# Self attention and ternary layer: order of ring places, place of the sums of sizes, engine of the binary weights' sums

### Which function is being tuned?

```python
# self attention (x: 64x256 per core, 16 heads of 16)
x = x + pe
q, k, v = x @ wq + bq, x @ wk + bk, x @ wv + bv          # split into heads
attn = softmax(q @ k.T / sqrt(16)); out = (attn @ v) @ wo + bo
h = out + x; return (h - mu) * rsqrt(var + eps) * gamma + beta
...
# ternary MLP, 256 -> 1024 -> 1024 -> 1024 -> 256
h = silu(x @ w1.T * s1) * (x @ w2.T * s2)
h = gelu(h @ h1.T * sh1); h = gelu(h @ h2.T * sh2)
return h @ w3.T * s3
...
# binary weights, two matrices of 256x1024 values
def _binarize(w):
    alpha = mean(abs(w), axis=1, keepdims=True)
    bw = alpha * sign(w)
    return w + (bw - w)          # both sums are computed
```

### What was edited?

The place in the ring that a new unit takes is no longer that of the unit ten before. Released units are sorted by the last reader: the two units of the binary weights stand in that order behind the ternary layer's units 4 and 8. TensorE's first sums of sizes come after the scores, and the second ones after the two products for the soft keys; ScalarE takes the second sizes later. The two elementwise sums of each binary weight run on VectorE inside the ternary layer, in place of GpSimd. The filler products ahead of the ternary layer's transposes are taken out.

```diff
 class Stream:
+        released = iter(sorted(range(len(widths)), key=lambda u: (held.get(u, u), u)))
         for u in range(len(widths)):
             fresh = u < SLOTS or second + SLOTS <= u < second + SLOTS + MORE_SLOTS
-            before = None if fresh else u - (SLOTS if u < second + SLOTS else SLOTS + MORE_SLOTS)
+            before = None if fresh else next(released)
...
 class SelfAttention: tensor
-        env.binary_weights.tensor_means(pe, 0)
         pe.wait_ge(self.q_ready, 1)
         pe.wait_ge(self.kbd_ready, GROUPS)
...
         last.then_inc(self.scores_done, 1)
-        env.binary_weights.tensor_means(pe, 1)
+        env.binary_weights.tensor_means(pe, 0)
         pe.wait_ge(self.probs_ready, 1)
...
         for u in range(2):
             env.soft_keys.tensor(pe, u)
+        env.binary_weights.tensor_means(pe, 1)
 SelfAttention: scalar
-        env.binary_weights.scalar_size(act, 1)
         act.wait_ge(self.shifted, 1)
...
         nc.scalar.copy(self.oT[:].rearrange("p g n -> p (g n)"), ps[:, 1, 0:GROUPS * S]).then_inc(self.o_ready, 1)
+        env.binary_weights.scalar_size(act, 1)
         for u in range(2):
             env.soft_keys.scalar(act, u)
 SelfAttention: gpsimd
         self.env.norm.root(pool)
-        self.env.binary_weights.gpsimd_change(pool, 0)
         self.env.norm.root(pool)
 class TernaryMlp: tensor
-        env.norm.tensor(pe, self.n, idle_bank=4)
+        env.norm.tensor(pe, self.n)
 TernaryMlp: gpsimd
         self.env.norm.root(pool)
-        weights.gpsimd_changed(pool, 0)
-        weights.gpsimd_change(pool, 1)
-        weights.gpsimd_changed(pool, 1)
 TernaryMlp: vector
         env.binary_weights.vector_signed(dve, 1)
         for i in range(2):
+            env.binary_weights.vector_changed(dve, i)
             dve.wait_ge(self.hidden_done, 4 * (i + 1))
 class BinaryWeights
-    def gpsimd_change(self, pool, i): ...
-    def gpsimd_changed(self, pool, i): ...
+    def vector_changed(self, dve, i):
+        self.env.stream.ready(dve, self.unit + i)
+        dve.wait_ge(self.signed, KD + i)
+        self.nc.vector.tensor_tensor(self.w[:, i], self.w[:, i], self.raw(i), ALU.subtract).then_inc(self.change_ready, 1)
+        dve.wait_ge(self.change_ready, i + 1)
+        self.nc.vector.tensor_tensor(self.w[:, i], self.raw(i), self.w[:, i], ALU.add).then_inc(self.w_ready, 1)
 build
+        binary, ternary = first_unit(BinaryWeights), first_unit(TernaryMlp)
-        env.stream = Stream(nc, env, keep, widths, ins["stream"], sum(k.UNITS for k in ORDER[:STAGES[1][0]]))
+        env.stream = Stream(nc, env, keep, widths, ins["stream"], sum(k.UNITS for k in ORDER[:STAGES[1][0]]),
+                            {binary: ternary + 5, binary + 1: ternary + 9})
```

More of the change, by code:

```diff
@@ L79, with __init__ @@
 class Stream:
-    def __init__(self, nc, env, mem, widths, source, second):
+    def __init__(self, nc, env, mem, widths, source, second, held):
         self.nc, self.widths, self.source = nc, widths, source
@@ L1496, in gpsimd @@
     def gpsimd(self, pool, step):
-        weights = self.env.binary_weights
         self.env.norm.root(pool)
-        weights.gpsimd_changed(pool, 0)
-        weights.gpsimd_change(pool, 1)
-        weights.gpsimd_changed(pool, 1)
     def vector(self, dve, step):
@@ L2695, in build @@
                                 "stored"))
-        env.stream = Stream(nc, env, keep, widths, ins["stream"], sum(k.UNITS for k in ORDER[:STAGES[1][0]]))
+        first_unit = lambda kind: sum(k.UNITS for k in ORDER[:ORDER.index(kind)])
+        binary, ternary = first_unit(BinaryWeights), first_unit(TernaryMlp)
+        env.stream = Stream(nc, env, keep, widths, ins["stream"], sum(k.UNITS for k in ORDER[:STAGES[1][0]]),
+                            {binary: ternary + 5, binary + 1: ternary + 9})
         env.act_chain, env.pool_chain, env.dve_chain = (Chain(None, signal(n)) for n in ("act_step", "pool_step", "dve_step"))
```

### What did one profiled run look like?

How to read it: one execution, slowest core, us unless ns; L and a number is a source line. 1 busy time by engine, 2 the same in 40 slices (tenths; PEclk the granted TensorE clock), 3 DMA queues, 4 the chain that set the end, 5 groups by cost and what they waited for, 6 DMA issues and landing times. The chain is left out here.

```text
span 489.2 us, 6893 instructions; the slowest of 8 cores (480.2 to 489.2 us)
## 1 busy us (share of the span) xinstructions
PE 424.2 (87%) x2822; PEld 264.3 (54%) x2822; DVE 203.2 (42%) x409; ACT 166.6 (34%) x291; POOL 109.0 (22%) x78
## 2 busy tenths in 40 slices
PE   2989999968999888989889669688897998998996
PEld 0643599966656564856655223236554565364353
DVE  0249137997512036365325650023312553455710
ACT  0236626463723143664232411012122542333211
POOL 0014326697330128200000617000000000310000
PEclk9979977888999999999978979999989998989999
DMA  8992040101999993500059951996400002580720
GB/s 229 345 346 78 14 161 0 44 0 58 258 358 329 340 332 100 173 1 1 1 167 295 310 141 29 316 295 281 171 0 1 1 2 87 161 356 1 235 88 5
DMA packets 12191, 74.76 MB, mean 153 GB/s; under 512 B 1408, under 2 KB 1792, under 8 KB 4608
## 3 DMA queue, kind: packets, MB, share of 16 engines
q1 hardware_dynamic: 12016, 74.19, 46.3%
q10 hardware_dynamic: 144, 0.13, 0.1%
HBM read 74.25 MB, written 0.07 MB: 152 GB/s over the span
## 5 line engine op out<-in xcount | busy, mean ns | idle before, releaser
L192 POOL TENSOR_TENSOR ln_rstd<-ln_mv,half_less 64x1 f32<-64x1 f32 x15 | 8.2, 545 | 219.2 <-DVE ln_mv L185 219.2
L139 PE MATMUL psum<-lk_weights_high,lk_xnT_part 128*128 128x256 f32 x128 | 40.3, 315 | 2.1 <-ACT lat_v L1002 1.7
L1021 POOL TENSOR_TENSOR lk_roots<-lk_sizes,half_less 128x8 f32<-128x8 f32 x16 | 30.2, 1887 | 40.0 <-DVE lk_sizes L1037 39.9
L140 PE MATMUL psum<-lk_weights_part,lk_xnT_part 128*128 128x256 f32 x128 | 38.3, 299 | 0.0
L141 PE MATMUL psum<-lk_weights_high,ctxT_part 128*128 128x256 f32 x128 | 38.1, 297 | 0.0
L150 PE MATMUL psum<-weight_ring,hT 128*64 128x512 f32 (+2 forms) x152 | 33.9, 576 | 0.4 <-DVE hT L209 0.4
L139 PEld LDWEIGHTS psum<-lk_weights_high,lk_xnT_part 128*128 128x128 f32 x128 | 26.5, 207 | 5.6 <-ACT lat_v L1002 3.1
L158 PE MATMUL psum<-consts 128*128 128x512 f32 x50 | 26.6, 657 | 2.0 <-PEq L2713 2.0
L140 PEld LDWEIGHTS psum<-lk_weights_part,lk_xnT_part 128*128 128x128 f32 x128 | 26.6, 208 | 0.0
L141 PEld LDWEIGHTS psum<-lk_weights_high,ctxT_part 128*128 128x128 f32 x128 | 26.5, 207 | 0.0
L989 ACT COPY lk_xn<-psum 128x512 f32<-128x512 f32 x16 | 9.4, 586 | 33.1 <-PE psum L141 33.1
(11 more groups left out here) (447 smaller groups left out, 858.9 us busy)
## 6 DMA issues: line engine op xcount, KB each, us to landing
weight_ring<-in_stream SPq DMA_DIRECT2D x41, 1024.0 KB, 10.6
more_weights<-in_stream SPq DMA_DIRECT2D x11, 1024.0 KB, 17.5
params<-in_params SPq DMA_DIRECT2D x2, 1202.0 KB, 17.7
weight_ring<-in_stream SPq DMA_DIRECT2D x3, 768.0 KB, 16.4
lk_weights<-in_latent_weights SPq DMA_DIRECT2D x4, 512.0 KB, 11.8
weight_ring<-in_stream SPq DMA_DIRECT2D x3, 512.0 KB, 8.7
moe_b<-in_b SPq DMA_DIRECT2D x2, 768.0 KB, 10.1
ctxT<-in_ctxT SPq DMA_DIRECT2D x2, 512.0 KB, 8.6
```

Source lines behind the costliest of these rows:

```text
L139: nc.tensor.matmul(out, sh, mh, start=(k == 0), stop=False)
L140: nc.tensor.matmul(out, sh, ml, start=False, stop=False)
L1021: nc.gpsimd.tensor_tensor(roots, sizes, env.half_less[:].broadcast_to(shape), ALU.pow).then_inc(self.rooted, 1)
```

### How fast was the old version?

| | |
|---|---|
| time before, median of 2 | 492.74 us (491.66 to 493.81) |
| profiled execution, its own time | 491.01 us |
| its span (slowest core, core 6) | 489.2 us |
| TensorE busy (share of the span) | 424.2 us (87%) |
| VectorE busy | 203.2 us (42%) |
| ScalarE busy | 166.6 us (34%) |
| GpSimd busy | 109.0 us (22%) |
| TensorE in the chain that ended last | 31% |
| ring loads in that chain | 2% |
| GpSimd sums of binary weights in that chain | 3% (two lines) |

### What was predicted before the run?

It took the self attention and ternary layers as strictly serial, one engine working while others wait. Gains of 4.0 + 3.6 + 1.2 + 3.5 = 12.3 us, less 1 us, took 492.74 us to 481.5 us, range 478 to 487 us.

### What happened to the run time?

The edit saved 2.3% of the run time.

| | before | after |
|---|---|---|
| median time | 490.89 us (10 runs, 488.54 to 493.81) | 479.49 us (11 runs, 477.81 to 480.75) |
| span of the profiled execution, slowest core | 489.2 us | 478.0 us |
| spans of the eight cores | 480.2 to 489.2 us | 471.0 to 478.0 us |

The ratio of the times is 0.9768, with a 95% interval of 0.9743 to 0.9793: 2.3% faster. The median of before is 1.85 us under the 492.74 us from which the forecast started, since more runs are in it. In the runs of the experiments further down many executions were slower because the cores of one die had a lower clock; only the times of the others are given, and since the traces with VectorE's sums alone, with GpSimd's sums back and with the old places of the sums of sizes are of such slower executions, I read those kernels mainly piece by piece and core by core.

The account below looks back on a forecast made before the run.

Parts of the forecast that it names:

- The scores wait for the first sums, 4.0 us: Self attention: scores no longer wait for TensorE's first sums of sizes (4.45 us); second sums' place under softmax is reused; 4.0 us gained.
- The norm, 3.6 us: Ternary layer's normalisation: the 4.57 us VectorE subtraction beside GpSimd's sum shortens, TensorE then decides, at about 279.6 instead of 283.2 us.
- The up products at the high clock, 1.2 us: Ternary layer: TensorE, working without a pause, starts the 16 up products at the high clock; 1.2 us gained.
- The waits for ring units, 3.5 us: Ternary layer: hidden products' waits of 2.19 and 1.32 us for units behind the binary weights' release go; 3.5 us gained.
- VectorE's sums fit into its waits: Ternary layer: the sums moved to VectorE, about 2.3 us each, fit into its waits of 6.9 and 13.6 us.
- 1 us off for new small waits on other cores: Deduction from the summed gain of 12.3 us: 1 us for new small waits on other cores.

### Why was the prediction right, and which steps were off?

The forecast was 481.5 us, 11.2 us under the 492.74 us of before; measured were 479.49 us, 11.4 us under 490.89 us. The main cause of the measured gain is that two waits were removed together, and the first pays in full only when the second goes too. GpSimd's 128x2048 sums held VectorE's 64x256 subtraction in the ternary layer's norm for 4.57 us instead of 0.41 us, and the ring's next loads stood behind the release of the binary weights, which came late. All pieces here are means over the eight cores. From the turn of self attention's probabilities to the end of the ternary layer before took 52.44 us. With the binary weights' sums moved to VectorE and the ring order changed, and the sums of sizes left where they were, it took 42.57 us, 9.9 us less. With the sums moved to VectorE alone it took 49.15 us, 3.3 us less, because half of what was won before the hidden layers was waited for in front of the ring (16.96 us instead of 13.29 us between two turns). With the ring order alone it took 49.53 us, 2.9 us less. So 3.7 of the 9.9 us come only with both. The third part, the new places of the sums of sizes, brings the scores forward and costs 2.0 us behind them (44.58 us with the whole change).

That the total came out so near is in part luck. In the two traced executions the mean of the eight spans fell by 9.3 us (485.0 to 475.7 us), against 11.2 us for the slowest cores: 11.8 us were gained in the stretch that the change touches (from the start of the second stage to the end of the ternary layer), 1.05 us were lost ahead of it and 1.42 us behind it, and no run ties these two losses to the change.

Point by point:

- "The scores wait for the first sums, 4.0 us": 3.8 us were gained from the start to the output product on the mean. The size depends on TensorE's clock there, which differs between the cores of one execution: over the first 10 us of the second stage it was granted at 0.53 to 0.55 on some (the low clock), at 0.83 on others and at 1.00 on the rest (the high clock). On cores at the low clock at the start the scores began 13.6 us after the start and now 9.4 to 9.6 us; on cores at the high clock 9.4 us and now 7.1 us. Up to the output product the gain is 4.0 us at the low clock and 2.9 us at the high one. The term was sized from a core at the low clock, and the mean lies near it because more cores of the trace after were at the high clock.
- "The norm, 3.6 us": 4.03 us. That TensorE and not VectorE would decide there, because the second sums come to lie before the transposes, was right: VectorE's subtraction ends at 272.27 us and the transposes begin at 273.59 us. With the sums of sizes left in their old place, this piece is 1.3 us shorter still.
- "The up products at the high clock, 1.2 us": 1.65 us. Their granted clock was 0.68 before (core 6) and 1.00 after (core 3). The same products took 3.65 us on all cores of the four kernels in which TensorE had had no long pause before them, and 5.0 to 6.5 us where it had waited 4.5 to 5.6 us for VectorE. The clock is a consequence of the wait here, and not a second cause: with the sums of sizes moved alone, the pause stayed and so did the slow products.
- "The waits for ring units, 3.5 us": 2.84 us on the mean over the cores. The 3.5 us were those of the slowest core; four cores waited 3.5 to 4.4 us in the kernel before and four 1.0 to 1.3 us. As the price of the ring order the term was too small, which the forecast didn't need to know: once the layer runs earlier, the old order costs 6.3 us.
- "VectorE's sums fit into its waits": they did, at 2.28 and 2.29 us each, with 3.85 us to spare in the first hidden layer.
- "1 us off for new small waits on other cores" is the step that missed in kind. No new waits came. What was given back inside the stretch, 0.56 us in the first hidden layer, is TensorE at the low clock: three cores spent 3.39 to 3.54 us on eight products that take 1.94 us elsewhere, with a granted clock of 0.53 on core 3. The waits ahead of these products (1.61 us for VectorE, 0.68 us for ScalarE) were the same on the other five cores and in the kernel before. It happened on seven of the sixteen cores of the two kernels that have both the new places of the sums of sizes and the short subtraction, and on none of the 48 cores of the other six kernels; why on these cores stays open.

What the new places of the sums of sizes are worth has to be read at like clocks. On cores at the low clock at the start they save 2.7 us of the stretch (61.85 to 59.12 us), on cores in between 1.5 to 1.8 us (58.6 to 58.9 us without them, 57.1 us with them). On cores at the high clock they save nothing clear (57.7 us without them, 57.5 to 58.1 us with them): the second sums before the transposes and the slower first hidden layer take back what the scores gain. Whether they help the whole kernel is open. The one run without them took 475.83 us, 14.6 us under before in its own comparison, against 11.4 us for the whole change, and the two weren't timed side by side.

The Trainium skill, "SBUF — State Buffer", section "Who interferes with whom", says that VectorE in a two-port mode, which `tensor_scalar` can enter, and GpSimd exclude each other on a shared pair of ports, and that the one that issues first has it for its whole instruction. The traces fit this: in the kernel before, GpSimd's sum began 0.06 us ahead of the subtraction, and the subtraction ended 0.14 us behind it. The subtraction took 4.57 or 4.58 us on all 32 cores of the four kernels with GpSimd's sums and 0.40 or 0.41 us on the 32 cores of the others. That it ran in a two-port mode no trace shows. The Trainium skill, "VectorE: DVE Perf Modes", section on the errata of TRN2, gives 2291 ns for an fp32 `tensor_tensor` add of 2048 elements. Here VectorE's subtraction of that size took 2.28 us and its add 2.29 us.

### What carries over to other kernels?

When a small VectorE operation shows a duration many times that of its twins and ends with a GpSimd operation, count the difference as a wait, and move the GpSimd work to a place where its successor waits anyway. When transfers are issued in order and each waits for a release, as here, the slowest reader of an early unit holds all later loads: order the places by the time of the last read, not by the order of loading. When two such waits follow each other, part of what the first gives back is waited for at the second: from the turn of the probabilities on, moving the sums to VectorE alone gained 3.3 us, the ring order alone 2.9 us, and both together 9.9 us. And where the clock differs between the cores of one execution, compare pieces at like clocks before a gain is given to the code.

### What did the runs show of the hardware that was not expected?

The same products of the gated latent attention, five layers behind the ternary layer and not touched by the change, took different times on the same core number. In the kernel before (core 2) this layer took 39.9 us, with a granted clock of 0.96 and 36.66 us of TensorE busy. In the kernel after it took 43.5 us, with a granted clock of 0.86 and 40.75 us busy. The windows of the kernel after, core 2 (stretch, then length, PE, PEld, DVE, ACT and POOL busy with counts, granted clock, DMA share, GB/s):

```profile
404.00:410.00 6.00, 6.00 (x38) 2.69 (x36) 4.26 (x11) 1.08 (x3) 2.41 (x3) 0.97 0.50 154
410.00:416.00 6.00, 5.50 (x23) 1.73 (x20) 0.16 (x1) 2.16 (x7) 1.17 (x2) 0.71 0.90 264
416.00:422.00 6.00, 6.00 (x32) 4.73 (x29) 2.69 (x5) 3.01 (x6) 1.27 (x1) 0.56 1.00 281
422.00:428.00 6.00, 6.00 (x40) 3.70 (x38) 3.26 (x5) 1.04 (x3) 0.00 (x0) 0.93 0.95 313
```

The clock granted is 0.71 and then 0.56, mostly at the lower of the two levels (1.2 GHz), in stretches in which TensorE was busy for 5.50 and 6.00 of 6 us and had paused for a few tenths of a us before. Over the eight cores this layer, from the output product of the layer ahead of it to its own, took 37.7 to 41.1 us in the kernel before (mean 39.5) and 38.4 to 43.2 us in the kernel after (mean 41.1): 1.6 us more, about as much as was lost behind the ternary layer in all. No run ties this to the change. All that follows the ternary layer took 164.3 to 169.4 us in the kernel before, 163.8 to 169.3 us in the kernel after, and 163.5 to 163.7 us on all eight cores with the ring order alone. Which executions and cores lose the clock wasn't tried. The Trainium skill, "TensorE: Matmul & The Clock Gate", Part 1, says that the chip sets the clock by how busy TensorE has been lately and knows only two levels; the traces here agree as far as that the same sixteen products took 3.67 us at a granted clock of 0.50 and 2.00 us at 1.00; which stretch tips the clock can't be read from them.
